# Inputs of the context stage loaded during the last batch of banded attention, and two reorderings behind it, in a two-layer decoder kernel

## The chip, the cores and the metric

The kernel is one program on one core of a Trainium2 chip. TensorE (PE in the profile), VectorE (DVE), ScalarE (ACT), GpSimd (POOL) and SyncE (SP, which here only issues transfers) run their own instruction streams and wait for each other through semaphores. The metric is the device time of one execution in microseconds.

## What is computed

Six residual steps on `x` (4 batches, 512 tokens, 512 features) and a context (4, 512, 256). Cut to what matters:

```python
x = x + banded_attention(layernorm(x))            # 16 heads, 4 key heads, window 128, rotary
x = x + context_attention(layernorm(x), ctx)      # weights from ctx alone
x = x + ffn(layernorm(x), lut, gate, up, down)    # weights are lut[index]
x = x + diff_attention(layernorm(x))              # softmax(a1 - lam * a2), 16 heads
x = x + ssm(ctx) * silu(layernorm(x))
x = x + mix(layernorm(x))                         # 8 factors

def context_attention(logits, ctx):
    energy = (ctx @ Wq.T + bq) @ (ctx @ Wk.T + bk).T
    return logits @ softmax(energy).T

def ssm(ctx):                                     # start of it
    xc = causal_conv(in_proj @ ctx, 4 taps)
    u = silu(xc + conv_bias)
    x_dbl = x_proj @ u                            # 16 step rows, 16 B rows, 16 C rows
    delta = softplus(dt_proj @ x_dbl[:16] + dt_bias)
    ...                                           # scan over time

def diff_attention(x):
    score = softmax(attn1 - lam * attn2)          # per head, over 512 keys
    ...
```

## The kernel before

The program is a row of stages with a barrier of all engines between them: setup, banded attention, context, feed-forward, differential attention, gate and mix. Each stage takes its memory, semaphores and PSUM banks anew. Inside a stage every engine has its own list of steps, written out by hand; a `Ring` deals the PSUM banks to the steps in TensorE's order, and its `full` and `free` semaphores link producer and consumer.

**Banded attention** (`stage_window_attention`) goes through the four batches, the last of them as code of its own behind a loop of three. Each batch has four groups of four heads. The query weights `wq` (128 partitions of 4 x 2048 numbers) are read for the last time by the projection of the last group, which comes one group ahead of its use. Beside the attention VectorE looks up the feed-forward weights in 64 chunks, 16 a batch (`Lookup`): a chunk of 128 x 260 indices is loaded by SP into one of two buffers (L341), VectorE makes four masks from it (L372, L375), eight leaves (L384) and seven selections (L394), and SP stores the result (L333). SP's list of one batch (`Lookup.sync`, L330) alternates: load the indices of chunk n once the masks of chunk n - 2 are made, then wait for chunk n - 1 and store it. The last group of a batch works on chunks 11 to 15; after chunk 15 VectorE has three additions to `x` left (L730).

**The context stage** (`stage_context`) serves the cross attention and the head of the state-space layer. SP first issues ten loads (L1028 to L1037) under three semaphores: `first_in` for batch 0 of the context and the input projection `w_in_t`, `attention_in` for `wq`, `wk`, `bq`, `bk`, and `rest_in` for `cols` (taps and biases), `w_x`, `w_dt` and the other three batches of the context. Then it loads the first two pieces of the weights to be split (L906). For batch 0 TensorE makes four tiles of context features (`context_features`, L1082), then queries and keys (L1074). ScalarE waits for `rest_in`, copies each tile into a padded buffer and makes the first tap (`pad`, `tap`, L1180, L1189), copies queries and keys (L1166), and applies SiLU to the four tiles of `u` (`silu`, L1197). VectorE makes the statistics of the layer norm, normalises (L228), waits for `rest_in`, and adds the taps 1 to 3 (`convolve`, L1283): tap 1 of all four tiles, then tap 2, then tap 3. TensorE's low-rank product (`low_rank`, L1091) waits until all four tiles of `u` are there; VectorE copies its result (L1252). The energies follow (`energies`, L1100), for which queries and keys must have been copied. GpSimd scales the tiles of `u` (`skips`, L1360). Batches 1 to 3 follow in the same manner, each one's features and taps made within the batch before.

**Differential attention** (`stage_diff_attention`) takes four groups of four heads per batch; a step is numbered n. The transposed scores of a group (`columns`, L2022, two heads a call) need a row of negated maxima. These come one group ahead: TensorE computes untransposed scores (`rows`, L2003, 16 per group), VectorE reduces each to its maxima (L2211), TensorE transposes the maxima (`negate`, L2012), VectorE negates them (L2219), and GpSimd issues a transfer that puts them into an extra row of `qs` (L2290). `weigh` (L2036) multiplies the exponentials with the values or with ones. Projections of the group after next are stacked into `qs` and `ks` by 24 small transfers of SP (L1947). In TensorE's pass, `st` counts the four tiles of keys, and the transpose stands at the end of `st == 1`:

```python
                        weigh(n, g, st, 1)
                        if st == 1 and rows_on:
                            negate(ring, i, rg)
```

## Time and profile before

| | us |
|---|---|
| median of 3 runs | 2369.32 (2367.61 to 2372.72) |
| the profiled execution, its own time | 2368.47 |
| its span, first to last instruction | 2366.7 |
| TensorE busy | 2140.0 (90%) |
| VectorE busy | 1733.8 (73%) |
| GpSimd busy | 1047.9 (44%) |
| ScalarE busy | 945.3 (40%) |
| mean granted TensorE clock | 0.967 of 2.4 GHz |

Busy shares are means over stages with different limits. Where a stage is held up is read from its timeline and its waits: a row of the timeline gives the start, the time taken, the engine, the line, output and inputs, how many instructions were merged, and in brackets how long the engine was idle before and what ended that idle time. A DMA row is the issue; the landing comes later. TensorE's ends are modelled, so its rows can overlap a little. The granted clock has two levels here, 0.5 (1.2 GHz) and 1.0 (2.4 GHz).

### The profile page before, as it was taken

The numbers are of one execution on the slowest core, as the hardware profiler recorded it, in microseconds if no ns is written. First come the engines' busy times: TensorE is split into PE (matmuls) and PEld (weight loads), VectorE is DVE, ScalarE is ACT, GpSimd is POOL, SyncE is SP. The second block draws the span as 40 slices with busy tenths as digits, with TensorE's granted clock in tenths as the row PEclk, the third lists the DMA queues.
The fourth block names the chain that finished last, engine by engine and source line by source line (L and its number), as shares of the span: only waits on it lengthen the run. The fifth ranks groups of instructions, "written<-read, shape, count | busy, mean of one in ns | idle before, by whom it ended". The sixth has DMA issues, their size and how long they took to land. (4 is left out here: it accounts for less than half of the span.)

```text
span 2366.7 us, 24942 instructions
## 1 busy us (share of the span) xinstructions
PE 2140.0 (90%) x7344; PEld 1099.1 (46%) x7344; DVE 1733.8 (73%) x2983; ACT 945.3 (40%) x1808; POOL 1047.9 (44%) x798
## 2 busy tenths in 40 slices
PE   6899999999999987997898898999789999999858
PEld 3455455455545543344546555464333434333334
DVE  3888888888888875886888899888465464645454
ACT  2433344244333335664646556374123232322321
POOL 3552434345345312334898998999211010110143
PEclk9999999999999998998999999999889999999879
DMA  7000000000000002657536445361422131222121
GB/s 268 23 19 19 18 27 18 23 19 18 18 19 22 23 23 94 230 196 287 180 116 215 163 149 202 107 218 63 132 72 77 44 78 44 73 69 54 45 111 54
DMA packets 95612, 214.87 MB, mean 91 GB/s; under 512 B 15880, under 2 KB 33160, under 8 KB 93080
## 3 DMA queue, kind: packets, MB, share of 16 engines
q1 hardware_dynamic: 82472, 166.67, 21.7%
q10 hardware_dynamic: 12528, 46.93, 5.7%
q8 instruction: 40, 0.66, 0.1%
q14 instruction: 60, 0.49, 0.1%
q0 software_dynamic: 512, 0.13, 0.0%
HBM read 146.30 MB, written 42.07 MB: 80 GB/s over the span
## 5 line engine op out<-in xcount | busy, mean ns | idle before, releaser
L1546 POOL TENSOR_TENSOR s_state<-s_b_rows,s_delta_u 128x1024 f32<-128x1024 f32 x128 | 303.4, 2383 | 37.4 <-DMA s_b_rows<-scan_bc 35.0
L1590 DVE TENSOR_TENSOR_SCAN s_state<-s_decay,s_state 128x512 f32<-128x512 f32 x256 | 304.7, 1210 | 15.6 <-ACT s_decay L1532 13.2
L848 POOL TENSOR_SCALAR a_prob<-a_prob,a_rsum 128x256 f32<-128x256 f32 x256 | 143.3, 579 | 379.0 <-DVE a_rsum L721 378.9
L1705 PE MATMUL c_bank<-c_xn_parts,c_w_parts 128*128 128x512 f32 (+1 forms) x1056 | 269.4, 405 | 6.3 <-DMA c_w_parts<-ffn_weights_lo 6.2
L1532 ACT ACTIVATE s_decay<-s_delta,s_a 128x512 f32<-128x512 f32 x256 | 173.4, 689 | 225.0 <-DVE s_state L1590 219.5
L384 DVE TENSOR_SCALAR f_picks<-f_mask,f_lut_xor,f_lut 128x260 int32<-128x260 int32 x512 | 228.7, 519 | 7.6 <-DVE f_mask L375 0.9
L1705 PEld LDWEIGHTS c_bank<-c_xn_parts,c_w_parts 128*128 128x128 f32 (+1 forms) x1056 | 195.9, 187 | 66.2 <-issue 20.4
L520 PE MATMUL a_bank<-a_xn_t,a_wq 128*128 128x512 f32 x512 | 224.3, 592 | 0.0
L581 PE MATMUL a_bank<-a_wo,a_out_t 128*128 128x512 f32 x512 | 222.3, 592 | 0.0
L2140 ACT ACTIVATE d_prob_t<-d_score 128x512 f32<-128x512 f32 x256 | 138.9, 595 | 194.6 <-PE d_score L2022 193.7
L394 DVE COPY_PREDICATED f_picks<-f_mask,f_picks 128x260 int32<-128x260 int32 x448 | 193.6, 491 | 21.1
L2211 DVE TENSOR_REDUCE d_mx<-d_bank 128x1 f32<-128x512 f32 x256 | 158.6, 683 | 33.7 <-PE d_bank L2003 32.0
L2290 POOL DMA_DIRECT2D d_qs<-d_neg_t x16 | 8.8, 552 | 381.5 <-DVE d_neg_t L2219 381.5
L640 ACT ACTIVATE a_prob<-a_score,a_neg_m 128x256 f32<-128x256 f32 x256 | 118.0, 476 | 134.0 <-DVE a_neg_m L716 133.3
L1718 PE MATMUL c_bank<-c_w_down,c_h_t 128*128 128x512 f32 (+1 forms) x352 | 162.6, 605 | 0.4
L1559 POOL TENSOR_TENSOR s_group<-s_group,s_state 128x1024 f32<-128x1024 f32 x64 | 152.6, 2384 | 6.3 <-DVE s_state L1598 6.3
L581 PEld LDWEIGHTS a_bank<-a_wo,a_out_t 128*128 128x128 f32 x512 | 97.3, 190 | 120.7 <-issue 120.5
L1598 DVE TENSOR_TENSOR s_state<-s_state,s_c 128x1024 f32<-128x1024 f32 x128 | 152.8, 1194 | 0.0
L520 PEld LDWEIGHTS a_bank<-a_xn_t,a_wq 128*128 128x128 f32 x512 | 97.3, 190 | 117.3 <-issue 116.7
L540 PE MATMUL a_score<-a_k_t,a_q_t 128*128 128x256 f32 (+1 forms) x512 | 127.5, 354 | 0.0
L839 POOL TENSOR_TENSOR a_rope_b<-a_rope_b,a_sin 128x512 f32<-128x512 f32 x80 | 103.4, 1293 | 51.1 <-ACT a_rope_b L654 51.1
L1985 PE MATMUL d_bank<-d_xn_t,d_w 128*128 128x512 f32 x256 | 119.2, 610 | 4.5 <-DMA d_w<-in_d_w 2.2
(210 smaller groups left out, 3617.7 us busy)
## 6 DMA issues: line engine op xcount, KB each, us to landing
s_b_rows<-scan_bc SPq DMA_DIRECT2D x64, 512.0 KB, 3.7
c_w_parts<-ffn_weights_hi ACTq DMA_DIRECT2D x39, 512.0 KB, 3.7
c_w_parts<-ffn_weights_lo ACTq DMA_DIRECT2D x39, 512.0 KB, 4.7
f_idx<-in_idx SPq DMA_DIRECT2D x64, 130.0 KB, 2.1
ffn_weights<-f_picks SPq DMA_DIRECT2D x64, 130.0 KB, 1.8
d_qs<-d_hi SPq DMA_DIRECT2D x128, 64.0 KB, 2.0
d_ks<-d_hi SPq DMA_DIRECT2D x128, 64.0 KB, 2.0
d_factor<-in_factors SPq DMA_DIRECT2D x16, 512.0 KB, 3.6
```

The costliest lines, as they stand in the source:

```text
L384: last = dve.tensor_scalar(picks[:, j, :], mask[:, 0, :], self.lut_xor[:, j:j + 1], self.lut[:, 2 * j:2 * j + 1], ALU.bitwise_and, ALU.bit ...
L394: last = self.nc.vector.copy_predicated(self.picks[:, j, :], self.mask[:, level + 1, :], self.picks[:, j + half, :])
L520: mm = nc.tensor.matmul(banks[b][:], w[:, k, :], xn_t[:, k, :], start=(k == 0), stop=(k == KD - 1))
L581: mm = nc.tensor.matmul(banks[b][:], out_t[:, tt, r * P:(r + 1) * P], wo[:, g * REPS + r, :], start=(r == 0), stop=(r == REPS - 1))
L1532: self.nc.scalar.activation(self.decay[u % 2][:], self.delta[:, h % 2, e, :], ACT.Exp, scale=self.a[:, h % 2 * 2 + e, n:n + 1]).then_inc(s ...
L1546: pool.tensor_tensor(self.state[:, s], row.broadcast_to([P, 2, T]), self.delta_u[:, h % 2], ALU.mult) \
L1559: pool.tensor_tensor(group, old if n == 1 else group, self.state[:, c % self.SLOTS], ALU.add) \
L1590: dve.tensor_tensor_scan(self.state[:, s, e, :], self.decay[u % 2][:], self.state[:, s, e, :], 0.0, ALU.mult, ALU.add).then_inc(self.scann ...
L1598: dve.tensor_tensor(self.state[:, s], self.state[:, s], row.broadcast_to([P, 2, T]), ALU.mult) \
L1705: mm = nc.tensor.matmul(banks[b][0:width[o], :], w_parts[:, n % SLOTS, w, at:at + width[o]], xn_parts[:, x_, k, :], start=((k, w, x_) == t ...
L1718: mm = nc.tensor.matmul(banks[b][:], h_t[0:width[o], o, tt * P:(tt + 1) * P], w_down[0:width[o], o, :], start=(o == 0), stop=(o == OT - 1))
L2211: nc.vector.tensor_reduce(mx[:, g, m // TT, m % TT:m % TT + 1], banks[b][:], AX_X, ALU.max) \
```

## The change

**Loads.** A class `ContextInputs` lays the ten inputs of the context stage into the memory of `wq`, now a tile `a_wq_then_context` that lives through both stages. SP issues the loads in the last batch of banded attention, which it now runs as code of its own: four before the index load of chunk 13 (the first after waiting until the last projection that reads `wq` has been done), three before that of chunk 14, three before that of chunk 15. SP waits for all ten at the end of the stage. The context stage issues and awaits none.

```diff
+    def load(self, sp, dram, n, loaded):
...
+        if n == 0:
+            sp.dma_start(self.w_in_t, tiled("m_in_t")).then_inc(loaded, 16)
+            sp.dma_start(self.ctx_t[:, 0], ctx[:, 0]).then_inc(loaded, 16)
+            sp.dma_start(self.wq, tiled("x_wq_t")).then_inc(loaded, 16)
+            sp.dma_start(self.wk, tiled("x_wk_t")).then_inc(loaded, 16)
+        elif n == 1:
+            sp.dma_start(self.cols, tiled("m_cols")).then_inc(loaded, 16)
+            sp.dma_start(self.w_x, tiled("m_x_t")).then_inc(loaded, 16)
+            sp.dma_start(self.w_dt, dram["m_dt_t"]).then_inc(loaded, 16)
+        else:
+            sp.dma_start(self.bq, dram["x_bq"].rearrange("(p o) -> p o", o=1)).then_inc(loaded, 16)
+            sp.dma_start(self.bk, dram["x_bk"].rearrange("(p o) -> p o", o=1)).then_inc(loaded, 16)
+            sp.dma_start(self.ctx_t[:, 1:], ctx[:, 1:]).then_inc(loaded, 16)
...
         for n in range(self.PER_PASS):
+            if n >= self.GROUPS[3] + 2 and between is not None:
+                between(n - self.GROUPS[3] - 2)
...
-            with sp.Fori(0, B) as i:
+            with sp.Fori(0, B - 1) as i:
                 lookup.sync(sp, i)
+
+            def load_context(n):
+                if n == 0:
+                    b, turn = ring.at(proj(LAST)[-1], B - 1)
+                    sp.wait_ge(ring.full[b], turn)
+                context.load(sp, dram, n, context_in)
+
+            lookup.sync(sp, B - 1, load_context)
             lookup.sync_end(sp)
+            sp.wait_ge(context_in, 16 * context.LOADS)
```

SyncE at the end of banded attention and the start of the context stage, before (L333 stores a chunk, L341 loads indices, L503 closes the loop, L1028 and L1029 are the first context loads):

```order
L341 DMA f_idx<-in_idx 128x260
L332 ISA
L333 DMA ffn_weights<-f_picks 128x260
L332 ISA
L333 DMA ffn_weights<-f_picks 128x260
L503 REGISTER_ALU
L503 COMPARE_AND_BRANCH
L486 UNCONDITIONAL_BRANCH
L1025 UNCONDITIONAL_BRANCH
L1028 DMA b_ctx_t<-in_ctx_t 128x2x512
L1029 DMA m_w_in<-in_m_in_t 128x2x512
```

The same place now, from the index load of chunk 13 on (L386 loads indices, L376 stores a chunk, L207 to L213 are the second and third batch of context loads):

```order
L386 DMA f_idx<-in_idx 128x260
L376 DMA ffn_weights<-f_picks 128x260
L207 DMA a_wq_then_context<-in_m_cols 128x4x7
L208 DMA a_wq_then_context<-in_m_x_t 128x4x48
L209 DMA a_wq_then_context<-in_m_dt_t 16x512
L386 DMA f_idx<-in_idx 128x260
L376 DMA ffn_weights<-f_picks 128x260
L211 DMA a_wq_then_context<-in_x_bq 128x1
L212 DMA a_wq_then_context<-in_x_bk 128x1
L213 DMA a_wq_then_context<-in_ctx_t 128x6x512
L386 DMA f_idx<-in_idx 128x260
L376 DMA ffn_weights<-f_picks 128x260 x2
```

The context loads have moved from behind the barrier to places ahead of three index loads; the first batch of four stands just ahead of these rows.

**Batch 0 of the context stage.** VectorE convolves before it normalises, and goes tile by tile (three taps of tile 0, then of tile 1 and so on); batches 1 to 3 keep the order tap by tap. ScalarE applies SiLU before it copies queries and keys. TensorE's low-rank product, in every batch, waits for one tile of `u` at a time.

```diff
+    taps, tiles = range(1, DC), range(ET)
+    tap_order = lambda i: [(tap, et) for tap in taps for et in tiles] if i else \
+        [(tap, et) for et in tiles for tap in taps]
...
-                pe.wait_ge(u_ready, (i + 1) * ET)
                 b = wait_free(m_ring, ("dbl", i))
                 for et in range(ET):
+                    pe.wait_ge(u_ready, i * ET + et + 1)
...
-            pe.wait_ge(first_in, 16 * 2)
             context_features(0)
-            pe.wait_ge(attention_in, 16 * 4)
             queries(0)
-            pe.wait_ge(rest_in, 16 * 4)
...
-            act.wait_ge(rest_in, 16 * 4)
             act.wait_ge(zeroed, 1)
             pad(0)
-            act.wait_ge(attention_in, 16 * 4)
+            silu(0)
             queries(0)
-            silu(0)
...
             norm_stats(nc, dve, norm, x, 0)
+            convolve(0)
             norm_apply(nc, dve, norm, x, 0)
-            dve.wait_ge(rest_in, 16 * 4)
-            convolve(0)
```

VectorE at the start of the context stage, before (L213 to L220 statistics, L228 normalising, L1283 taps, L1252 the copy of the low-rank result):

```order
L1320 MEMSET m_padded 128x4x3
L213 BN_STATS b_stats<-x_res 128x6 x4
L217 BN_AGGR b_mean_var<-b_stats 128x2 x4
L220 TENSOR_SCALAR b_var_eps<-b_mean_var 128x4
L228 TENSOR_SCALAR b_xn<-x_res,b_mean_var,b_rstd 128x512 x4
L1283 SCALAR_TENSOR_TENSOR m_conv<-m_padded,m_cols,m_conv 128x512 x12
L1252 COPY m_dbl<-m_bank 48x512
```

The same now (L271 normalising, L1314 taps, L1284 the copy):

```order
L1351 MEMSET m_padded 128x4x3
L256 BN_STATS b_stats<-x_res 128x6 x4
L260 BN_AGGR b_mean_var<-b_stats 128x2 x4
L263 TENSOR_SCALAR b_var_eps<-b_mean_var 128x4
L1314 SCALAR_TENSOR_TENSOR m_conv<-m_padded,a_wq_then_context,m_conv 128x512 x12
L271 TENSOR_SCALAR b_xn<-x_res,b_mean_var,b_rstd 128x512 x4
L1284 COPY m_dbl<-m_bank 48x512
```

The twelve taps have changed places with the four normalising instructions.

**Differential attention.** TensorE transposes the maxima after the first score products of `st == 2`, not at the end of `st == 1`.

```diff
                         elif st < TT - 1:
                             columns(n, g, st + 1, 0)
+                        if st == 2 and rows_on:
+                            negate(ring, i, rg)
...
                         weigh(n, g, st, 1)
-                        if st == 1 and rows_on:
-                            negate(ring, i, rg)
```

TensorE in one group, before (L2003 untransposed scores, L2036 weighing, L2012 the transpose, L2022 score products):

```order
L2003 MATMUL d_bank<-d_ks,d_qs 128x512 x2
L2036 MATMUL d_acc_sum<-d_prob_t,ones 32x512 x4
L105 REGISTER_ALU
L2012 MATMUL d_bank<-ident,d_mx 16x128
L2021 REGISTER_ALU
L2022 MATMUL d_score<-d_qs,d_ks 128x512 x2
L2036 MATMUL d_acc<-d_prob_t,d_v 32x512 x4
```

The same now (L2032, L2065, L2041 and L2051 in their place):

```order
L2032 MATMUL d_bank<-d_ks,d_qs 128x512 x2
L2065 MATMUL d_acc_sum<-d_prob_t,ones 32x512 x4
L2050 REGISTER_ALU
L2051 MATMUL d_score<-d_qs,d_ks 128x512 x2
L105 REGISTER_ALU
L2041 MATMUL d_bank<-ident,d_mx 16x128
L2065 MATMUL d_acc<-d_prob_t,d_v 32x512 x4
```

The transpose has moved behind two score products.

## Rows read from the trace of the kernel before

**Rows 1.** Page, slices: busy tenths of VectorE and of the DMA engines, 59.2 us each.

```profile
DVE  3888888888888875886888899888465464645454
DMA  7000000000000002657536445361422131222121
```

**Rows 2.** Timeline of VectorE, last batch of banded attention, chunks 13 and 15, last additions.

```profile
863.91 0.30 DVE L372 TENSOR_SCALAR f_mask<-f_idx 128x260 int32<-128x260 int32 x1
...
877.99 0.30 DVE L372 TENSOR_SCALAR f_mask<-f_idx 128x260 int32<-128x260 int32 x1
...
885.14 1.88 DVE L730 TENSOR_TENSOR x_res<-a_bank,x_res 128x512 f32<-128x512 f32 x3
```

**Rows 3.** Timeline of SP's queue: index loads 13 and 15, first and last context load.

```profile
856.04 0.33 SPq L341 DMA_DIRECT2D f_idx<-in_idx  x1
...
871.44 0.33 SPq L341 DMA_DIRECT2D f_idx<-in_idx  x1
...
888.20 0.40 SPq L1028 DMA_DIRECT2D b_ctx_t<-in_ctx_t  x1
...
893.14 0.42 SPq L1037 DMA_DIRECT2D b_ctx_t<-in_ctx_t  x1
```

**Rows 4.** Timeline of all engines, start of the context stage, 888 to 921 us.

```profile
893.52 9.69 PE L1082 MATMUL m_bank<-b_ctx_t,m_w_in 128*128 128x512 f32 x16 [10.85 <-DMA m_w_in<-in_m_in_t]
...
900.61 1.07 ACT L1180 COPY m_padded<-m_bank 128x512 f32<-128x512 f32 x2 [31.05 <-DMA b_ctx_t<-in_ctx_t]
...
901.57 0.73 ACT L1189 ACTIVATE m_conv<-m_padded,m_cols 128x512 f32<-128x512 f32 x1
...
902.43 0.75 DVE L1283 SCALAR_TENSOR_TENSOR m_conv<-m_padded,m_cols,m_conv 128x512 f32<-128x512 f32 x1 [7.90 <-ACT m_conv L1189]
...
904.53 6.72 DVE L1283 SCALAR_TENSOR_TENSOR m_conv<-m_padded,m_cols,m_conv 128x512 f32<-128x512 f32 x10 [0.34 <-ACT m_conv L1189]
...
909.29 2.71 ACT L1197 ACTIVATE m_u<-m_conv,m_cols 128x512 f32<-128x512 f32 x4 [0.62 <-DVE m_conv L1283]
...
917.45 3.70 PE L1100 MATMUL b_bank<-b_k_t,b_q_t 128*128 128x512 f32 x8
```

**Rows 5.** DMA issues of the whole span: issuer, count, KB each, median us to landing.

```profile
f_idx<-in_idx SPq DMA_DIRECT2D x64, 130.0 KB, 2.1
...
a_wq<-in_wq_t SPq DMA_DIRECT2D x4, 1024.0 KB, 14.1
...
d_ks<-d_lo SPq DMA_DIRECT2D x64, 64.0 KB, 2.0
...
b_ctx_t<-in_ctx_t SPq DMA_DIRECT2D x1, 1536.0 KB, 7.5
```

**Rows 6.** TensorE's waits, differential attention, 1730 to 2262 us: us, times, longest.

```profile
PE d_bank L2012 <- DVE d_mx L2211: 14.6, 15, 1.0
...
PE d_score L2022 <- DMA d_qs<-d_neg_t: 3.0, 1, 3.0
```

**Rows 7.** Timeline of VectorE and TensorE, one group of differential attention, 1915 to 1920 us.

```profile
1915.20 3.08 DVE L2211 TENSOR_REDUCE d_mx<-d_bank 128x1 f32<-128x512 f32 x5 [0.57 <-PE d_bank L2003]
...
1918.34 0.28 PE L2012 MATMUL d_bank<-ident,d_mx 128*16 128x128 f32 x1 [0.89 <-DVE d_mx L2211]
1918.42 0.73 PE L2022 MATMUL d_score<-d_qs,d_ks 97*128 97x512 f32 x2
1919.08 1.06 PE L2036 MATMUL d_acc<-d_prob_t,d_v 128*32 128x512 f32 x8
```

**Rows 8.** Windows, 897 to 898 us: busy by engine, granted clock, DMA share, GB/s.

```profile
897.00:898.00 1.00, 1.00 (x3) 0.39 (x2) 0.00 (x0) 0.00 (x0) 0.00 (x0) 0.50 1.02 397
```

**Rows 9.** Tile `m_delta_u`, VectorE's product with `u`: ns min/median/max.

```profile
L1310 DVE TENSOR_TENSOR m_delta_u<-m_log1p,m_u x16: 678/682/1097, 956.4 to 1077.4; 128x512 f32<-128x512 f32 x16
```

**Rows 10.** Timeline of SP's queue and TensorE, end of a group, 1948 to 1955 us.

```profile
1948.24 2.49 SPq L1947 DMA_DIRECT2D d_ks<-d_lo  x4
...
1953.59 0.99 PE L2022 MATMUL d_score<-d_qs,d_ks 97*128 97x512 f32 x2 [0.45 <-ACT d_prob_t L2140]
```

More of the change, by code:

```diff
@@ L172, in gpsimd, with __init__, part @@
         self.nc.gpsimd.tensor_tensor(self.rstd[:], self.var_eps[:], minus_half[:], ALU.pow)
+class ContextInputs:
+    PARTS = 3
+    def __init__(self, wide):
+        taken = 0
+        def part(*shape, rows=P):
+            nonlocal taken
+            start, taken = taken, taken + math.prod(shape)
+            return wide[0:rows, start:taken]
+        self.ctx_t = part(B, KC, T).rearrange("p (b k t) -> p b k t", b=B, k=KC)
+        self.w_in_t = part(KC, DI).rearrange("p (k e) -> p k e", k=KC)
+        self.wq = part(KC, QK).rearrange("p (k o) -> p k o", k=KC)
+        self.wk = part(KC, QK).rearrange("p (k o) -> p k o", k=KC)
+        self.w_x = part(ET, DR + 2 * DS).rearrange("p (k o) -> p k o", k=ET)
+        self.cols = part(ET, DC + 3).rearrange("p (k o) -> p k o", k=ET)
+        self.w_dt = part(DI, rows=DR)
+        self.bq, self.bk = part(1), part(1)
+        assert taken <= wide.shape[1]
+    def load(self, sp, dram, n, loaded):
+        ctx = dram["ctx_t"].rearrange("b (k p) t -> p b k t", p=P)
+        tiled = lambda name: dram[name].rearrange("(k p) o -> p k o", p=P)
+        if n == 0:
[11 more added lines that the diff above has]
+            sp.dma_start(self.ctx_t[:, 1:], ctx[:, 1:]).then_inc(loaded, 16)
+    LOADS = 10
 class Norm:
@@ L328, in step_value, with sync @@
         return (i * self.PER_PASS + n) * self.STEPS + steps + 1
-    def sync(self, sp, i):
+    def sync(self, sp, i, between=None):
         def store(n):
@@ L396, in choose, with stage_window_attention @@
             last.then_inc(self.step_done, 1)
-def stage_window_attention(core, sb, psum, dram, x, consts, scratch):
+def stage_window_attention(core, sb, psum, dram, x, consts, scratch, wide):
     nc = core.nc
     scale = 1.0 / math.sqrt(HD)
-    wq = sb("a_wq", [P, KD, HEADS * HD], F32)
+    wq = wide[:].rearrange("p (k o) -> p k o", k=KD)
+    context = ContextInputs(wide)
+    context_in = core.sem("a_context_in")
     wk = sb("a_wk", [P, KD, KV * HD], F32)
@@ L1276, in convolve @@
             def convolve(i):
-                for tap in range(1, DC):
-                    for et in range(ET):
-                        if tap == 1:
-                            dve.wait_ge(first_tap, i * ET + et + 1)
-                        else:
-                            dve.wait_ge(conv_step, i * TAPS + (tap - 2) * ET + et + 1)
-                        nc.vector.scalar_tensor_tensor(
-                            out=conv[:, et, :], in0=padded[:, et, tap:tap + T], scalar=cols[:, et, tap:tap + 1],
-                            in1=conv[:, et, :], op0=ALU.mult, op1=ALU.add).then_inc(conv_step, 1)
+                for tap, et in tap_order(i):
+                    if tap == 1:
+                        dve.wait_ge(first_tap, i * ET + et + 1)
+                    else:
+                        dve.wait_ge(conv_step, i * TAPS + tap_order(i).index((tap - 1, et)) + 1)
+                    nc.vector.scalar_tensor_tensor(
+                        out=conv[:, et, :], in0=padded[:, et, tap:tap + T], scalar=cols[:, et, tap:tap + 1],
+                        in1=conv[:, et, :], op0=ALU.mult, op1=ALU.add).then_inc(conv_step, 1)
             def add(i, tt):
@@ L2545, in program @@
         core.clear()
-        with ExitStack() as held:
-            stage_window_attention(core, *keeper(held), dram, x, consts, scratch)
-        core.clear()
-        for stage in (stage_context, stage_ffn, stage_diff_attention, stage_gate_and_mix):
+        with ExitStack() as both:
+            wide = keeper(both)[0]("a_wq_then_context", [P, KD * HEADS * HD], F32)
+            with ExitStack() as held:
+                stage_window_attention(core, *keeper(held), dram, x, consts, scratch, wide)
+            core.clear()
+            with ExitStack() as held:
+                stage_context(core, *keeper(held), dram, x, consts, scratch, ahead, wide)
+            core.clear()
+        for stage in (stage_ffn, stage_diff_attention, stage_gate_and_mix):
             with ExitStack() as held:
```

31 lines of the change are left out of this document (5 added, 26 removed).

## The prediction

> **What bounds the kernel now.** I read the page's slices first, then the timelines of every engine around the two places that the diff touches, then the waits of the differential attention. In the slices [rows 1] look at the sixteenth digit, 887 to 947 us: VectorE falls from 8 to 5 there and is back at 8 in the next two, while the DMA engines had been under a tenth in all of the banded attention but its first slice. So the transfer engines are idle just before a stage that begins by waiting for transfers.
>
> The tail of banded attention is VectorE's. The last chunk of the weight lookup (chunk 15) starts at 877.99 and the last three additions start at 885.14 and take 1.88, so VectorE ends at 887.0 [rows 2]; SP issues the first context load at 888.20 [rows 3]. Then [rows 4]: TensorE starts its first product at 893.52 after 10.85 us idle, released by the DMA of `m_w_in`. ScalarE starts padding only at 900.61, because its one wait covers all ten loads and the last of them, 1.5 MB issued at 893.14 [rows 3], takes 7.5 us to land [rows 5]. First taps follow at 901.57, VectorE's convolution from 902.43 to 911.25 (904.53 + 6.72), SiLU from 909.29 to 912.0, TensorE's low-rank product behind it, and the first energies at 917.45. From there the stage is a chain without such a gap (VectorE's 8s in rows 1), so what the first energies gain the stage gains.
>
> In differential attention the waits [rows 6] put 14.6 us, 15 times, on TensorE's transpose of the maxima (L2012), waiting for VectorE's maxima. One group of heads shows it [rows 7]: five maxima run from 1915.20 to 1918.28; the transpose starts at 1918.34 after 0.89 idle; two score products follow at 1918.42 and the next weighing at 1919.08.
>
> **1. The loads in banded attention.** SP issues them after the stores of chunks 11, 12 and 13, each batch ahead of one index load. The ten issues leave the context stage and lengthen SP's queue ahead of index loads 13, 14 and 15; behind those stand the stores of chunks 12 to 15, and VectorE waits for the indices. Batch one: the index load that went out at 856.04 [rows 3] now goes some 2.2 us later (four issues at 0.55, the spacing of the ten between 888.20 and 893.14), behind 1.25 MB. In the context stage `m_w_in`, second in the queue, had landed by 893.5, 5.3 us after the first issue; with two small loads more I take 6.5, so 862.6, against the start of chunk 13 at 863.91 [rows 2]. No cost. Batch two is three small loads: 1.7 us more of issuing within a chunk that lasts 7 us (two chunks from 863.91 to 877.99), and I take none. Batch three is the tight one: index load 15 went out at 871.44; now `bq`, `bk` and the 1.5 MB come first, so the large load is issued at about 872.5 and index 15 at 873.1. If it overtakes the large load, it lands 2.1 later [rows 5], at 875.2: no cost. If it must follow a landing of 7.5, it is there at 880.3 (0.3 for its own bytes), 2.3 us after 877.99. DMA at full rate moved 397 GB/s [rows 8], so 1.57 MB need 4.0 us, plus the 2.1 of a short load: 878.6, some 0.7 late. I take **+0.7**, bounds 0 to +2.3. It moves VectorE's tail one to one. The wait for all ten loads at SP's end costs nothing: they have landed by 880, and VectorE ends at 887.
>
> The Trainium skill ("DMA: Bandwidth & Descriptors", section on queues, rings and completion order) says that on each DMA engine the descriptors of one ring are consumed in ring order, which speaks against putting 1.5 MB ahead of an index load. By it alone the indices cannot overtake, and the bound of +2.3 would be nearer; the sum would be 2351.1.
>
> **2. The start of the context stage.** TensorE needs no DMA and starts about 0.15 after the first issue did, at 888.35, which is 5.17 earlier. Its clock was still at the low level, 0.50, at 897 to 898 [rows 8], after the idle 10.85 us; I keep the same low stretch of 5.2 us. Eight passes took 3.70 at the high level (0.46 each, the energies in rows 4), so a low pass costs 0.85 to 0.9. The four feature tiles are ready at 891.9, 894.4, 896.1 and 898.0. ScalarE copies (0.54 each) and makes first taps (0.73): the first tap of tile 0 comes after the copy of tile 1 and ends at 895.7; the last ends near 899.8.
>
> VectorE, after its statistics, now convolves before it normalises. **By tile**, each of the twelve taps depends on the one before. A tap standing alone took 0.75 and ten overlapped ones 0.67 each [rows 4]; I take 0.75: 9.0 us. GpSimd now scales the first tiles of `u` while the last taps run; VectorE's product with `u`, 0.68 alone, is seen at up to 1.10 [rows 9], and I add 0.8 for four taps (bounds 0 and 1.7). The convolution ends at 895.7 + 9.8 = 905.5. SiLU follows tile by tile; its table load is over by 901.1, and the last tile ends 0.7 after its last tap, at 906.2. Query and key copies, now behind SiLU on ScalarE, take 0.7 each: 907.6. TensorE's low-rank product takes tiles as they come and has two passes left after 906.2, so 907.1 to 908. Energies start at about 907.6 instead of 917.45: **-9.8**. Bounds: -5.2 if only TensorE's earlier start arrives, -12 if taps overlap fully and the clock rises sooner. The normalisation moved behind the convolution takes 1.9 and ends by 907.4, just as the low-rank copy wants VectorE; the transposes that use it come after the next batch's features. The first weight pieces, queued behind the ten loads before, now go out first; ScalarE wants them much later. For batches 1 to 3 the per-tile wait in the low-rank product gains nothing that I count: VectorE, which takes its result, is busy with older work.
>
> A page bears on the 0.75: the Trainium skill ("VectorE: DVE Perf Modes", "The DRAIN you can't avoid") has dependent vector operations cost no more than independent ones. By it twelve taps would take 8.1, and the sum would be 0.9 lower; no row here shows a chain of dependent taps.
>
> **3. The transpose of the maxima.** Two score products (0.66 from 1918.42 to 1919.08) move ahead of it in each of 15 groups [rows 7]. Their inputs are long there, so they run while VectorE finishes its maxima; the wait falls from 0.97 to about 0.3 and the transpose itself stays where it was, or 0.1 later. So each group ends 0.66 earlier: **-9.9**. Below: 0 if something else holds the next group's start; above: -14.6, all of the wait. What is late next? SP's last four stacking copies start at 1948.24, are issued by 1950.7 [rows 10] and land 2.0 later [rows 5], the last near 1952.2; the next group's products that need them start at 1953.59 [rows 10], so 1.4 of slack becomes 0.7. The maxima's own transfer is waited for once in the stage (3.0 us, rows 6), ahead of the first group, which is not touched.
>
> **Sum.** The profiled execution took 2368.47 (span 2366.7 and 1.77 around it), 0.85 below the median of 2369.32. 2368.5 + 0.7 - 9.8 - 9.9 = **2349.5 us**. Its own range, with the bounds above, is 2343 to 2355.
>
> **Rivals.**
> *The context stage gives half back.* TensorE at the low clock through the sparse low-rank passes, or VectorE slowed by GpSimd, leaves only the 5.2 of the earlier start: 2354.1. For it: the low level in rows 8 after a gap. Against: VectorE's idle 7.9 before its first tap [rows 4] goes whichever way the clock stands. Chance 0.10.
> *The differential attention gives nothing back*: stacking copies or ScalarE's exponentials (0.45 idle at 1953.59, rows 10) hold each group's start. 2359.4. For it: slack of only 0.7. Against: both chains start from TensorE's own products, which come earlier too. Chance 0.10.
> *Slower: the loads starve the lookup, and do not arrive early either.* At the start of banded attention a 1 MB load took 14.1 us in a crowded queue [rows 5]. At that pace 1.25 MB take 17.6 where 7.9 are free, so chunk 13 is 10 us late, and the 1.5 MB take 21.2, where 5.5 are free, so chunk 15 is 15.7 late: 25.4 on VectorE's tail against 19.7 gained, 2374.2. It decides from a pace of 12 us per MB on. Against: the slices show DMA at 0 there [rows 1], and the same loads moved 397 GB/s [rows 8]. Chance 0.03.
> *More than counted*: nearly the whole 14.6 and 12 in the context stage, 2342. Chance 0.05.
>
> **Numbers.** The forecast has 0.72. Range 2343 to 2360: it takes in the forecast's own bounds and the first two rivals, and leaves out 0.08. A difference of under 0.2% (4.7 us) cannot be told from none here; faster than that are all cases but the starving one: 0.95, same 0.02, slower 0.03.
>
> **What would show it.** Right: the first context product within 0.3 us of the barrier, no DMA wait there; first energies 19.5 to 22 us after the end of VectorE's tail (30.4 before); index 15 waited for by at most 2.3; the transpose's wait at 4 to 5 us in 15,. Wrong: VectorE idle before masks of chunks 13 or 14; taps by tile above 0.9 each; the score products of the next group waiting for `d_ks`, `d_qs` or the exponentials for longer than now.

## The result, and the profile after

| us | before | after |
|---|---|---|
| median (6 runs each) | 2373.76 (2367.61 to 2378.49) | 2355.99 (2350.89 to 2361.18) |
| profiled execution, its own time | 2368.47 | 2361.18 |
| its span | 2366.7 | 2359.4 |
| mean granted TensorE clock | 0.967 | 0.962 |

The ratio is 0.9931, with a 95% interval of 0.9916 to 0.9946: 16.4 us less (12.8 to 19.9). It is not the quotient of the two medians, which lie 17.8 apart; what is given below as us less always comes from the ratio. Forecast were 19.0 less and 2349.5, in a range of 2343 to 2360. The profiled execution of after is the slowest of its six, and it has, with one other, the lowest clock of the six: 0.962; the fastest, 2350.89, has 0.970. So the two traces are compared stage by stage first, and the stages by their own clock. The windows view gives the five stages: banded attention with the setup, context, feed-forward, differential attention, and gate with mix. Columns are the stretch, its us, the busy time (and instructions) of TensorE, its weight loads, VectorE, ScalarE and GpSimd, then the granted clock, the DMA share and GB/s. Before:

```profile
0.00:888.30 888.30, 840.09 (x2784) 440.92 (x2784) 718.02 (x1627) 321.03 (x865) 353.30 (x424) 0.99 0.12 37
888.30:1083.80 195.50, 167.58 (x448) 75.07 (x448) 146.58 (x275) 114.92 (x196) 54.85 (x53) 0.92 0.46 168
1083.80:1680.70 596.90, 524.62 (x1728) 319.44 (x1728) 512.74 (x531) 323.96 (x408) 529.78 (x228) 0.97 0.48 166
1680.70:2259.70 579.00, 531.68 (x2128) 220.70 (x2128) 298.17 (x446) 167.20 (x307) 64.33 (x56) 0.96 0.26 70
2259.70:2366.70 107.00, 76.02 (x256) 43.01 (x256) 58.27 (x109) 18.23 (x33) 45.62 (x37) 0.87 0.22 87
```

After, the same view:

```profile
0.00:893.50 893.50, 845.08 (x2785) 443.43 (x2785) 718.31 (x1627) 320.97 (x865) 352.83 (x424) 0.99 0.13 40
893.50:1081.50 188.00, 170.90 (x448) 75.83 (x448) 148.32 (x275) 115.37 (x196) 55.58 (x53) 0.93 0.43 159
1081.50:1686.60 605.10, 536.27 (x1728) 326.99 (x1728) 512.81 (x530) 323.93 (x408) 529.91 (x228) 0.94 0.46 164
1686.60:2252.80 566.20, 528.59 (x2128) 219.32 (x2128) 297.63 (x446) 167.28 (x307) 64.28 (x56) 0.98 0.26 72
2252.80:2359.40 106.60, 77.08 (x256) 44.30 (x256) 57.41 (x109) 18.25 (x33) 45.55 (x37) 0.84 0.22 86
```

The differences are +5.2, -7.5, +8.2, -12.8 and -0.4. The diff touches nothing in the feed-forward stage, and yet it is the second largest of them: TensorE is busy 11.7 us longer there with the same 1728 products, at a clock of 0.94 instead of 0.97. The experiments below show that stage at the shorter and at the longer time with the instructions of either kernel.

**Tail of banded attention.** VectorE's timeline after (start, us, engine, line, output and inputs, and in brackets the idle time ahead with what ended it), the masks of chunks 13 and 15 and the last additions, answers to [rows 2]:

```profile
866.76 0.30 DVE L417 TENSOR_SCALAR f_mask<-f_idx 128x260 int32<-128x260 int32 x1
...
883.19 0.29 DVE L417 TENSOR_SCALAR f_mask<-f_idx 128x260 int32<-128x260 int32 x1 [2.48 <-DMA f_idx<-in_idx]
...
890.33 1.88 DVE L786 TENSOR_TENSOR x_res<-a_bank,x_res 128x512 f32<-128x512 f32 x3
```

SP's queue just ahead, the 1.5 MB of context and index load 15 behind it, answers to [rows 3]:

```profile
875.05 0.43 SPq L213 DMA_DIRECT2D a_wq_then_context<-in_ctx_t  x1
875.53 0.54 SPq L386 DMA_DIRECT2D f_idx<-in_idx  x1
```

Chunk 13 is 2.85 us later than in [rows 2], and not through a load: VectorE waits for nothing there. Nor is it the program: a second execution of it (the first experiment below) has chunk 13 at 861.35, 2.56 us earlier than before. The start of the stage does not explain it either, since the first products with the cosines start 2.3 to 2.5 us later in both of these executions (26.78 and 26.94 instead of 24.49). Where on the way the time goes was not followed. The loads' own part is the 2.48 at chunk 15. From chunk 13 to the context stage it is 26.7 us (893.45 - 866.76) where it was 24.4 (888.3 - 863.91).

**Start of the context stage.** The timeline of TensorE, ScalarE and VectorE after, answering to [rows 4]:

```profile
893.42 9.25 PE L1119 MATMUL m_bank<-a_wq_then_context 128*128 128x512 f32 x16 [7.89 <-PEq L125]
...
899.76 0.72 ACT L1223 ACTIVATE m_conv<-m_padded,a_wq_then_context 128x512 f32<-128x512 f32 x1
...
900.52 10.09 DVE L1314 SCALAR_TENSOR_TENSOR m_conv<-m_padded,a_wq_then_context,m_conv 128x512 f32<-128x512 f32 x12 [3.86 <-ACT m_conv L1223]
...
910.64 0.72 ACT L1231 ACTIVATE m_u<-m_conv,a_wq_then_context 128x512 f32<-128x512 f32 x1 [2.57 <-DVE m_conv L1314]
...
911.41 1.06 PE L1128 MATMUL m_bank<-m_u,a_wq_then_context 128*48 128x512 f32 x2 [1.95 <-ACT m_u L1231]
...
912.66 3.67 PE L1137 MATMUL b_bank<-b_k_t,b_q_t 128*128 128x512 f32 x8 [0.19 <-ACT b_k_t L1200]
```

TensorE starts with the barrier, released by its own queue and no longer by a DMA. Measured from VectorE's first statistics (888.3 before, 893.45 now), the features start at 0.0 instead of +5.2, the first vector tap at 7.1 instead of 14.1, and the first energies at 19.2 instead of 29.15: 10.0 us earlier. They start 20.45 us after the end of VectorE's tail (892.21), within the 19.5 to 22 that the prediction had set, and the first product comes with the barrier. The features still cost 9.25, against 9.69 in [rows 4], and their first 3.6 us are again at a granted clock of 0.50, as in [rows 8]: the products at the low clock have only moved to the front.

**Differential attention.** TensorE's waits in that stage (us, times, longest), answering to [rows 6]: first the one for ScalarE's exponentials before, then after.

```profile
PE d_score L2022 <- ACT d_prob_t L2140: 7.2, 14, 0.7
```

```profile
PE d_score L2051 <- ACT d_prob_t L2169: 6.6, 13, 0.7
PE d_bank L2041 <- DVE d_mx L2240: 6.2, 16, 1.7
...
PE d_score L2051 <- DMA d_ks<-d_lo: 0.7, 1, 0.7
```

One group after, VectorE's maxima and TensorE, answering to [rows 7]:

```profile
1918.26 3.08 DVE L2240 TENSOR_REDUCE d_mx<-d_bank 128x1 f32<-128x512 f32 x5 [0.57 <-PE d_bank L2032]
...
1920.43 0.73 PE L2051 MATMUL d_score<-d_qs,d_ks 97*128 97x512 f32 x2
...
1921.40 0.28 PE L2041 MATMUL d_bank<-ident,d_mx 128*16 128x128 f32 x1 [0.23 <-DVE d_mx L2240]
1921.60 0.64 PE L2065 MATMUL d_acc<-d_prob_t,d_v 128*32 128x512 f32 x4
```

The score products now run while VectorE finishes, the idle time ahead of the transpose falls from 0.89 to 0.23, and the weighing follows the transpose at once: it starts 3.34 after the maxima began instead of 3.88. The transposes of the stage, all 16 of them (ns min/median/max, then first and last start), before and after:

```profile
L2012 PE MATMUL d_bank<-ident,d_mx x16: 269/269/373, 1729.4 to 2211.1; 128*16 128x128 f32 x16
```

```profile
L2041 PE MATMUL d_bank<-ident,d_mx x16: 269/270/373, 1735.3 to 2208.1; 128*16 128x128 f32 x16
```

From the first to the last it is 472.8 us instead of 481.7: 8.9 less. The experiments bear this term out. The loads alone, whose transpose stands where it was before, have 481.6 here, and the seven other executions with the moved transpose have 472.4 to 474.0, so the term is 7.6 to 9.3. The other 3.9 of the stage's 12.8 lie behind the last transpose (44.7 us to the next stage instead of 48.6) and are not the transpose's: that piece is 45.1 in the loads alone, and 44.5 to 48.4 in those seven.

So the trace answers to the terms of the sum with +2.5 for the index load, -10.0 for the start of the context stage and -8.9 for the transpose: 16.4 less. That the ratio gives the same 16.4 (0.0069 of 2373.76) to the tenth is chance, since its interval is 7 us wide. The two profiled executions are only 7.3 apart. The 9.1 between the two figures are made up of 8.2 in the feed-forward stage, 2.7 in banded attention and 2.5 in the rest of the context stage, less the 3.9 just named and 0.4 in the last stage. The experiments had to show that they are not the change.

### The profile page after: what moved, and what is told of

The parts are those of the page before. It is cut to its first block and busy times, and to the rows that moved or that the text cites. A ratio compares the mean times of both kernels' runs of the same rounds, so it can differ in the third digit from the quotient of the medians.

```text
span 2359.4 us, 24859 instructions
## 1 busy us (share of the span) xinstructions
PE 2157.9 (91%) x7344; PEld 1109.9 (47%) x7344; DVE 1734.5 (74%) x2983; ACT 945.8 (40%) x1808; POOL 1048.2 (44%) x798
## 5 line engine op out<-in xcount | busy, mean ns | idle before, releaser
L1734 PE MATMUL c_bank<-c_xn_parts,c_w_parts 128*128 128x512 f32 (+1 forms) x1056 | 276.2, 413 | 6.3 <-DMA c_w_parts<-ffn_weights_lo 6.2
L1734 PEld LDWEIGHTS c_bank<-c_xn_parts,c_w_parts 128*128 128x128 f32 (+1 forms) x1056 | 201.4, 192 | 68.8 <-issue 21.4
L576 PE MATMUL a_bank<-a_xn_t,a_wq_then_context 128*128 128x512 f32 x512 | 224.3, 592 | 0.0
L576 PEld LDWEIGHTS a_bank<-a_xn_t,a_wq_then_context 128*128 128x128 f32 x512 | 97.3, 190 | 117.3 <-issue 116.7
```

The lines of the kernel that those rows point to most:

```text
L576: mm = nc.tensor.matmul(banks[b][:], w[:, k, :], xn_t[:, k, :], start=(k == 0), stop=(k == KD - 1))
L1734: mm = nc.tensor.matmul(banks[b][0:width[o], :], w_parts[:, n % SLOTS, w, at:at + width[o]], xn_parts[:, x_, k, :], start=((k, w, x_) == t ...
```

## The experiments

Before was timed again in between: 2369.62 (median of 21) beside the first four kernels, 2369.98 (of 10) beside the last four.

### The change again

The changed kernel as it is, timed again.

> The whole change once more. Theory (the parts add up, and the rest of the span is TensorE's clock): the context stage 186 to 189 us from its first statistics to the first normalising of the feed-forward stage, the differential attention 566 to 569, index 15 waited for by 2.2 to 2.7 us; the feed-forward stage anywhere between 597 and 606, and the more of it at the low clock, the longer (8 us more for 32 us more of low clock). Rival (the change itself slows the feed-forward stage, through where its tiles lie): 604 to 606 again, whatever the clock.

Measured: 2350.34 (2347.11 to 2354.94), ratio 0.9924 [0.9908 to 0.9940], 18.0 us less. Its profiled execution takes 2347.73, with stages of 887.9, 185.6, 603.1, 562.8 and 106.6; the context stage and the differential attention come out below the expected 186 and 566. The terms of the sum are there again: 2.36 of waiting for index 15, energies 18.7 after the first statistics, 472.6 from the first transpose to the last. Against the first execution of the same program, 13.4 us are gone, 5.6 of them in banded attention and 2.4 in the context stage. That difference of one program with itself is nearly as large as the whole effect, and it shows what a single pair of profiled times is worth here. In the third batch of the context stage lies an example: the features take 9.93 in the first execution, with a granted clock of 0.50 from 1011.6 to 1016.0, and 8.65 in the second, with 0.60 from 1004.0 to 1008.0. After, then the second execution:

```profile
1011.55 9.93 PE L1119 MATMUL m_bank<-a_wq_then_context 128*128 128x512 f32 x16
...
1019.33 0.75 DVE L1314 SCALAR_TENSOR_TENSOR m_conv<-m_padded,a_wq_then_context,m_conv 128x512 f32<-128x512 f32 x1 [6.23 <-ACT m_conv L1223]
```

```profile
1004.09 8.65 PE L1119 MATMUL m_bank<-a_wq_then_context 128*128 128x512 f32 x16 [0.84 <-ACT m_dt L1239]
...
1010.58 0.75 DVE L1314 SCALAR_TENSOR_TENSOR m_conv<-m_padded,a_wq_then_context,m_conv 128x512 f32<-128x512 f32 x1 [3.60 <-ACT m_conv L1223]
```

VectorE's wait for the first tap of the next batch is 2.6 longer in the first execution.

### Each half alone

Before with the transpose moved and nothing else:

```diff
+                        if st == 2 and rows_on:
+                            negate(ring, i, rg)
...
-                        if st == 1 and rows_on:
-                            negate(ring, i, rg)
```

> The kernel before with nothing but the later transpose of the maxima. Theory: differential attention 566 to 569 us instead of 579.0, of which 10 are the transpose's wait in the pass (14.6 falls to 4.5) and up to 3 a clock that stands high for longer; context stage 195 to 196; ratio to before about 0.9955. Rival (the wait moves on): 577 to 579, with the 10 us reappearing ahead of the next group's products.

Measured: 2362.17 (2352.23 to 2370.99), ratio 0.9965 [0.9951 to 0.9979], 8.3 us less. Its profiled execution is the slowest of the twelve, 2370.99. Differential attention takes 568.6, within what was expected; the context stage, which is that of before and was expected at 195 to 196, takes 202.1 at a clock of 0.90 instead of 0.92, with the first energies 30.7 after the first statistics (29.15 in before). The wait of the transpose has fallen as in the whole change:

```profile
PE d_bank L2012 <- DVE d_mx L2211: 6.3, 16, 1.7
```

The other half is the change with those two hunks undone:

> The change with the transpose back at its old place. Theory: start of the context stage to first energies 19 to 20 us instead of 29.2, banded attention 2.2 to 2.7 longer through index 15, differential attention 577 to 581; net 6 to 8 us, ratio about 0.997. Rival (the loads' part gives nothing back, because the stage is bound by VectorE behind the energies): context stage still 193 to 196.

Measured: 2358.31 (2357.24 to 2364.71), ratio 0.9966 [0.9952 to 0.9979], 8.1 us less (the medians are 11.3 apart). The energies start 19.1 after the first statistics and index 15 is waited for by 2.29, as expected. Differential attention was expected at 577 to 581 and takes 573.0, although the wait of the transpose is back:

```profile
PE d_bank L2041 <- DVE d_mx L2240: 16.2, 16, 1.7
```

The two halves give 8.3 and 8.1, together 16.4; the whole gives 18.0 beside the same runs of before. Within intervals of 3 to 4 us either way they add up, and neither is seen to take from the other. In their feed-forward stages, the transpose alone (the memory layout of before) and then the loads alone (the layout of after):

```profile
1091.90:1695.20 603.30, 532.91 (x1728) 325.72 (x1728) 513.03 (x531) 323.96 (x408) 529.76 (x228) 0.95 0.47 164
```

```profile
1078.80:1675.90 597.10, 524.50 (x1728) 319.50 (x1728) 512.87 (x531) 323.96 (x408) 529.55 (x228) 0.97 0.47 166
```

The longer stage stands with the old layout and the shorter one with the new. Up to the end of that stage, the transpose alone runs the instructions of before, and the loads alone those of the change. A layout that costs 8 us there, a rival for the +8.2 of the first comparison, falls: the stage takes 597 at a clock of 0.97 and 603 to 605 at 0.94 or 0.95, with either.

### The index load ahead of the context loads

The three batches of loads go behind the index load instead of ahead of it:

```diff
-            if n >= self.GROUPS[3] + 2 and between is not None:
-                between(n - self.GROUPS[3] - 2)
...
+            if n >= self.GROUPS[3] + 2 and between is not None:
+                between(n - self.GROUPS[3] - 2)
```

> The change with each of the last three index loads issued ahead of its batch of context loads. Theory (index 15 waits behind 1.5 MB in the same queue): VectorE does not wait for indices, banded attention ends 2.5 us earlier than in the whole change against its own chunk 13, and the store of chunk 14, now behind the 1.5 MB, delays nothing; 2.5 us faster than the whole change. Rival (the 1.5 MB slows any transfer beside it, whichever is issued first, or the store of chunk 14 takes its place as what VectorE waits for): 1 to 3 us of waiting remain.

Measured: 2351.13 (2345.72 to 2358.35), ratio 0.9921 [0.9904 to 0.9938]. In the timeline of SP and VectorE the index load is first in the queue, and chunk 15 starts without a wait:

```profile
870.33 0.43 SPq L384 DMA_DIRECT2D f_idx<-in_idx  x1
...
871.77 0.43 SPq L213 DMA_DIRECT2D a_wq_then_context<-in_ctx_t  x1
...
877.06 0.30 DVE L417 TENSOR_SCALAR f_mask<-f_idx 128x260 int32<-128x260 int32 x1
```

From chunk 13 to the context stage it is 24.3 us again, as before (24.4), so the wait was the loads' and goes with their place. The median does not show the 2.4 us, since runs of one kernel lie 7 to 19 us apart: the expected 2.5 us are neither shown nor excluded by it. The features took 10.0 instead of 9.25 and the energies came at 20.0 instead of 19.2, so at least 0.8 was given back at the low clock in this execution (0.50 up to 893.0, 5.7 us after the features' start).

### The orders of batch 0

Two kernels take back what the change reordered in batch 0. The first has the taps tap by tap again:

```diff
-    tap_order = lambda i: [(tap, et) for tap in taps for et in tiles] if i else \
-        [(tap, et) for et in tiles for tap in taps]
+    tap_order = lambda i: [(tap, et) for tap in taps for et in tiles]
```

> The change with the taps of batch 0 in the old order (tap 1 of all tiles, then tap 2, then tap 3). Theory (the last tile sets the end, and its first tap comes at about 11 us after the stage's first statistics in either order, with 6 more us of taps behind it): convolution ends within 0.5 us of where it does by tile (17.2 after the statistics' start), first energies 19 to 20 after it; no difference that can be measured. Rival (by tile is what lets SiLU and the low-rank product run ahead): energies 2 to 3 us later.

Measured: 2354.04 (2347.16 to 2357.63), ratio 0.9932 [0.9909 to 0.9954]. The taps, SiLU, the low-rank product and the energies:

```profile
902.32 6.71 DVE L1313 SCALAR_TENSOR_TENSOR m_conv<-m_padded,a_wq_then_context,m_conv 128x512 f32<-128x512 f32 x10 [0.96 <-ACT m_conv L1222]
...
907.09 2.71 ACT L1230 ACTIVATE m_u<-m_conv,a_wq_then_context 128x512 f32<-128x512 f32 x4 [2.88 <-DVE m_conv L1313]
907.95 3.60 PE L1127 MATMUL m_bank<-m_u,a_wq_then_context 128*48 128x512 f32 x8 [3.47 <-ACT m_u L1230]
...
911.49 3.70 PE L1136 MATMUL b_bank<-b_k_t,b_q_t 128*128 128x512 f32 x8
```

The energies start 19.4 after the first statistics, 0.2 later than in the change. Tap by tap, ten taps take 0.67 each, as in [rows 4], and the last four end close together; by tile the chain is dearer, but all passes save the last two are done when it ends. That the order by tile would matter, the rival, does not show.

The second kernel goes further: queries and keys ahead of SiLU, and the normalisation ahead of the convolution, as before.

```diff
-            silu(0)
             queries(0)
+            silu(0)
...
-            convolve(0)
             norm_apply(nc, dve, norm, x, 0)
+            convolve(0)
```

> The change with all three reorderings of batch 0 taken back (taps, SiLU behind queries and keys, normalising ahead of the convolution); the loads and the per-tile wait of the low-rank product stay. Theory (the loads are the gain; VectorE idles 3 to 4 us ahead of its first tap, which covers the normalising of 1.9): energies 18.5 to 20 us after the statistics' start, the same time as the change. Rival: 2 us or more later.

Measured: 2355.90 (2350.71 to 2361.12), ratio 0.9949 [0.9931 to 0.9968]. The energies start at 19.4 again: the normalisation fills the time in which VectorE would wait for the first tap, and its idle time there is 0.56 instead of 3.86. Two of the three reorderings so move work between gaps that are there in either order; 0.2 us is what the traces give for all three. The interval of its ratio overlaps that of the change, 0.9908 to 0.9940, though its middle lies 6 us higher, and no row shows where more than 0.2 us would be lost in this batch.

### The low-rank product's wait

One wait for all four tiles, as before, with the rest of the change in place:

```diff
+                pe.wait_ge(u_ready, (i + 1) * ET)
                 for et in range(ET):
-                    pe.wait_ge(u_ready, i * ET + et + 1)
```

> The change with the low-rank product waiting for all four tiles of u again. Theory: in batch 0 the product's eight passes (3.4 to 3.6 us) instead of its last two (1.1) follow the last SiLU, so energies come 1.8 to 2.5 us later, 21 to 22 after the statistics' start; batches 1 to 3 the same, because VectorE takes the result late there; 2 us slower than the change. Rival (queries and keys, copied after SiLU, set the energies anyway): no difference.

Measured: 2352.82 (2348.2 to 2357.41), ratio 0.9936 [0.9918 to 0.9954]. The low-rank product and VectorE's copy of its result:

```profile
905.74 5.11 PE L1128 MATMUL m_bank<-m_u,a_wq_then_context 128*48 128x512 f32 x8 [5.31 <-ACT m_u L1231]
...
910.89 0.68 DVE L1284 COPY m_dbl<-m_bank 48x512 f32<-48x512 f32 x1 [3.83 <-PE m_bank L1128]
```

All eight passes now come after the last tile, behind 5.31 us of idle time, and take 5.11 instead of the 3.60 of the kernel above; the energies start at 22.6, 3.4 later than in the change and later than the expected 21 to 22. That difference, 1.5 of the 3.4, stands beside a granted clock of 0.50 from 905.7 to 908.0, behind the idle time. The intervals of the run times are too wide to show 3.4 us. The wait for all tiles together with the old orders was not run, so what the wait by tile is worth there stays open.

### The gap ahead of the stage filled

The kernel with the index load first, and 36 products of a constant mask with the identity, into a PSUM bank that is free by then, at the end of TensorE's list in banded attention. They compute nothing that is used.

```diff
+            pe.wait_ge(exp_done[0], B * PER_SLOT + 1)
+            for _ in range(36):
+                nc.tensor.matmul(score[0][:, 0, :], consts.ident_bf[:], consts.mask_bf[:, 0, :], start=True, stop=True)
```

> The kernel with the index loads first, and 36 products of the mask with the identity (into a score bank that nobody reads any more) at the end of TensorE's list in banded attention, added work of some 4 us that fills part of its idle time before the barrier. Theory (TensorE begins the context stage at the low clock because it idled): the features of batch 0 take 6.9 to 7.3 us instead of 9.25, first tap 2 us earlier, energies 17 to 18 us after the statistics' start, 2 us faster than with the index loads first alone; the barrier comes no later. Rival (the gap that is left is enough for the clock to fall): 9 us again, the same time.

Measured: 2350.33 (2344.77 to 2360.58), ratio 0.9918 [0.9895 to 0.9941]. TensorE's added products, features and energies:

```profile
881.36 4.09 PE L685 MATMUL a_score<-mask_bf,ident_bf 128*128 128x256 bf16 x36
887.10 7.11 PE L1122 MATMUL m_bank<-a_wq_then_context 128*128 128x512 f32 x16 [1.65 <-PEq L125]
...
904.20 5.19 PE L1140 MATMUL b_bank<-b_k_t,b_q_t 128*128 128x512 f32 x8 [0.16 <-ACT b_k_t L1203]
```

With 1.65 us idle ahead instead of 5.56, the features take 7.11 at a granted clock of 1.00 throughout, and the energies start 17.1 after the first statistics, 2.9 earlier than with the index load first alone. The energies take 5.19, but they took 5.11 there too, so the 2.9 is still there behind them, and the context stage takes 186.8 instead of 189.6. Against the change itself, whose energies take 3.67, 1.5 of the 2.1 by which they start earlier is gone within that row, and its context stage takes 188.0 and 185.6 in its two executions. It is the best median of the eight, by 0.01 us: no version beats the change by more than runs differ, and the expected 2 us against the index load first alone are not clear of that.

## Why the prediction was right

**The sum.** The difference of 19.0 forecast lies within the measured interval, 12.8 to 19.9, and the three terms are each found in the traces. That the time itself, 2355.99, misses 2349.5 by 6.5 is mostly the base: the forecast started from one execution of 2368.47, and the six runs of before have a median of 2373.76, 5.3 higher. The repetition, 2350.34 beside a before of 2369.62, comes within 1 us of the forecast time; that is in part luck, since the medians of the changed program differ by 5.65 between the two groups of runs, and those of before by 4.14. The range that the prediction calls its own, 2343 to 2355, is narrower than what its bounds add up to, 2341.9 to 2365.6, and 2355.99 lies outside it.

**Loads, +0.7 taken, 2.3 to 2.5 measured.** The mechanism was right, and so was the absence of a cost at chunks 13 and 14. The value chosen between the bounds was wrong, the term "the 0.7 late": it let the index load share the full rate with the large one. The runs have it at the upper bound of 2.3, the case in which it must follow the landing of 1.5 MB: the six traces with the loads ahead show 2.29 to 2.48, five of them a little above the bound and the sign of being right (at most 2.3), and the two with the index first show none. In the trace of after, index load 15 is issued 0.48 behind the large one and lands 7.5 us later, where such a load took 2.1 [rows 5]. The Trainium skill ("DMA: Bandwidth & Descriptors", section on queues, rings and completion order), whose ring order spoke for that bound, agrees with all eight traces.

**Start of the context stage, -9.8 taken, -10.0 measured at the energies.** The steps came as worked out: from the start of the features, the convolution ends after 17.2 us, as forecast (905.5 - 888.35), and the energies start after 19.2, as forecast (907.6 - 888.35). One reading was off without changing the sum: ScalarE's wait in before covers four of the ten loads, not all; the 1.5 MB that ends it is among them. There are two parts of the chain to be read apart. VectorE's timeline of after in narrow stretches, so that the taps separate, and GpSimd beside it:

```profile
902.76 1.53 DVE L1314 SCALAR_TENSOR_TENSOR m_conv<-m_padded,a_wq_then_context,m_conv 128x512 f32<-128x512 f32 x2
...
907.23 2.27 DVE L1314 SCALAR_TENSOR_TENSOR m_conv<-m_padded,a_wq_then_context,m_conv 128x512 f32<-128x512 f32 x2
...
909.54 1.06 DVE L1314 SCALAR_TENSOR_TENSOR m_conv<-m_padded,a_wq_then_context,m_conv 128x512 f32<-128x512 f32 x1
```

```profile
906.67 3.40 POOL L1390 TENSOR_SCALAR m_d_u<-m_u,a_wq_then_context 128x512 f32<-128x512 f32 x3 [8.91 <-ACT m_u L1231]
```

The first nine taps take 6.71 (900.52 to 907.23), 0.75 each as forecast. The last tile's three take 3.38 (907.23 to 910.61) beside GpSimd's scaling, 1.1 more than three at 0.75, against the 0.8 that the sum allowed. That the scaling is the cause is argued, since no run took it away; for it speaks that with the taps in turn the four normalising instructions stand beside the same scaling and take up to 0.91 each, instead of the 0.54 that they take in before. So "taps by tile above 0.9 each" was not met over the twelve (0.84), though it was over the last three. That dependent operations cost no more, which the prediction took from the Trainium skill ("VectorE: DVE Perf Modes", "The DRAIN you can't avoid", where eight copies take as long with a semaphore after each as with one after the last), does not carry over to this chain: a dependent tap came 0.78 after the one before it (the row at 902.76 is two in 1.53), an independent one 0.67 after (6.71 for ten).

What the sum credited is due to the loads and to the wait by tile. With the loads and the new orders, but one wait for all tiles of `u`, the energies stand at 22.6, 6.6 us earlier than before; the wait by tile brings the other 3.4. The orders of taps, SiLU and normalisation, told at length in the prediction, are worth 0.2 beside that wait.

The -10.0 is one pair: with the transpose alone, whose start of the stage is that of before, the energies came at 30.7, and in the second execution of the change at 18.7, so the gain there is 10 to 12. How much of it the stage keeps is less certain. It took 195.5 in before's trace and 202.1 in that of the transpose alone, which has the same stage; in the five traces of the change and of the kernels that differ from it by less than half a microsecond here (the change twice, the loads alone, both kernels of batch 0's orders) it took 185.6 to 189.0, on average 188.0. So 7.5 to 14 are gone, and the width of that range comes from before's side, where the same instructions had a clock of 0.92 and 0.90.

**Transpose, -9.9 taken, -8.9 measured.** From the first transpose to the last it is 0.59 on average over 15 groups instead of 0.66. In the group shown, the transpose starts 3.14 after the maxima begin, before and after, as the prediction had it; the weighing comes 0.54 earlier. The wait of the 15 groups fell from 14.6 to about 4.5 (6.2 less the 1.7 of the first, which stands ahead of them), as written. The stacking copies are waited for once, 0.7, and not at all before: by the letter a sign of being wrong, but the slack worked out from [rows 10] had announced that much. The wait for the exponentials did not grow (6.6 instead of 7.2). The step that was off is the 0.66 itself, the whole time from the score products to the weighing: before, the score products started 0.08 after the transpose, and now the weighing starts 0.20 after it, so 0.12 of the 0.66 comes back. Modelled ends let rows overlap, and what a row costs is seen from the start of the next.

**Rivals.** The starving of the lookup did not come: VectorE waited at neither chunk 13 nor chunk 14, and at chunk 15 by 2.5 instead of 15.7. That nothing is gained in differential attention is excluded by the transpose alone (8.3 us). That half of the context stage is given back would leave the loads alone, with the index load's measured price, 2.7 us faster than before (5.2 less 2.5); they are 8.1 faster, and 5.0 at the least. What no rival spoke of is the clock of stages that the change does not touch: 6 to 8 us in the feed-forward stage, with the instructions of either kernel. The same before less the two executions of the change gives 7.3 and 20.7, so no verdict could have rested on one pair of profiled runs; the ratios over all runs, 16.4 and 18.0, are what stands near the forecast 19.0.

## What to carry to other kernels

Loads that a stage begins by waiting for go where the transfer engines are idle, in memory that is read for the last time early; but behind every small load that someone waits for soon: here 130 KB behind 1.5 MB were waited for by 2.3 to 2.5 us, and ahead of it not at all. In a chain over tiles, see first that each consumer waits for one tile at a time: here that one wait was worth 3.4 us at the first energies, and three reorderings beside it 0.2. Put the transposing or copying step that waits for another engine behind work that needs nothing from it, and count what it frees from the starts of the next group, not from the durations of the rows moved.

## What was not expected

The feed-forward stage took 597 us in four of the ten traces (granted clock 0.97), 600.5 in one (the old orders of batch 0, 0.96) and 603 to 605 in five (0.94 to 0.95), and both ends are found with the instructions of either kernel. One place in the middle of the stage shows two forms of what TensorE does: a product that waits for VectorE's state, and the four behind it. The first fence is of the transpose alone, the second of the loads alone.

```profile
1451.61 0.50 PE L1489 MATMUL s_c<-s_c_parts,s_c_pick 128*128 128x512 f32 x1 [2.12 <-DVE s_state L1598]
1451.94 3.09 PE L1498 MATMUL s_y<-s_group,ident 128*128 128x512 f32 x4
```

```profile
1433.83 0.51 PE L1518 MATMUL s_c<-s_c_parts,s_c_pick 128*128 128x512 f32 x1 [2.12 <-DVE s_state L1627]
1434.18 1.88 PE L1527 MATMUL s_y<-s_group,ident 128*128 128x512 f32 x4
```

Behind the same wait of 2.12 us the four products take 3.09 in the long form and 1.88 in the short one. The clock over the four products is 0.59 in the first and 1.00 in the second. Before goes as the second (1.88), after as the first (3.03); of the ten traces the five longest stages have the long form, the other five the short one. What decides between the two was not tried and stays open. That neither half of the change decides it is shown by these two kernels: up to the end of that stage each runs the same instructions as the kernel that had the other form.
